# An attention layer with a ternary feed-forward: three stages in a row, and the same work interleaved by attention slot

### What is the reference?

```python
qkv = einsum('bsi,oi->bso', x, W_qkv); Q, K, V = to_heads(split(qkv, 3))
Q, K = apply_rope(Q), apply_rope(K)
attn = softmax(where(causal, Q @ K.T / sqrt(64), -inf))
x = layernorm(x + (attn @ V) @ W_o.T)
s = max(act_scale, 1e-5)
x_dq = clip(round(x / s), -127, 127) * s
x = layernorm(x + x_dq @ (ternary_weight - 1).T + bias)
```

### What does the change do?

The projections are cut into items of one 128x512 product over 1024 inputs, and a chunk's Q comes from the first 256 columns of the same loaded x: the key tiles are reordered so that the core's own rows lead in each chunk. The items of slot 0 (chunks 0 and 1, 40 items) run first. While slot s is in attention, the 40 items of slot s+1 are spread over its units, each share of an item's 8 steps issued between the scores of unit u and the values of unit u-2; in slot 3 it is the first 55 of 80 pieces of the output stage (O: product with W_o, T: transpose, F: ternary product), and the other 25 follow the attention. PSUM now holds two scores tensors, one pAV and one pSM (before two of each), and two banks pX for projections and output pieces; VectorE copies pAV to SBUF (avs) at each iteration's end. Key and value buffers go from three to two, exponential buffers from three to four. The value evictions and the two layer norms' scalings move from ScalarE to VectorE; the ternary weights are converted on GpSimd at the beginning of slot 3. Queries are 512 rows of a slot as before, the units' edges are regrouped with the same widths.

The core of the diff:

```diff
 def build_nc():
...
-    x_ownT = ap(nc.dram_tensor("x_ownT", [4, 128, 8, 512], F32, kind="ExternalInput"))
...
-                for i in range(1, NJOB):
-                    for q in range(4):
-                        kq_tile(i, q)
-                        if i < NKJOB:
-                            v_tile(i, q)
...
-            k_run = [sbp(f"k_run{i}", [128, 4096], BF16) for i in range(3)]
-            v_run = [sbp(f"v_run{i}", [128, NKT * 128], BF16) for i in range(3)]
-            exp_b = [sbp(f"exp_b{i}", [128, 1024], BF16) for i in range(3)]
-            pAV = [psp(f"pAV{i}", [128, 512], F32) for i in range(2)]
-            pSM = [psp(f"pSM{i}", [128, 512], F32) for i in range(2)]
...
-                for g in range(NT):
-                    ffn(g)
-                    if g + 1 < NT:
-                        xq_transpose(g + 1)
-                    if g + 3 < NT:
-                        o_proj(g + 3)
...
+        k_run = [sb(f"k_run{i}", [128, 4096], BF16) for i in range(2)]
+        v_run = [sb(f"v_run{i}", [128, NKT * 128], BF16) for i in range(2)]
+        exp_b = [sb(f"exp_b{i}", [128, 1024], BF16) for i in range(4)]
+        avs = [sb(f"avs{i}", [128, 512], F32) for i in range(2)]
+        pAV = ps("pAV", [128, 512], F32)
+        pSM = ps("pSM", [128, 512], F32)
+        pX = [ps(f"pX{i}", [128, 512], F32) for i in range(2)]
...
+ITEMS = [("K", c, q, e) for q in range(4) for c in range(2) for e in range(2)]
+ITEMS += [("V", c, i, h) for h in range(2) for c in range(2) for i in range(4)]
+ITEMS += [("Q", c, q, 0) for q in range(4) for c in range(2)]
+for _s in range(1, NSLOT):
+    _a, _b = 2 * _s, 2 * _s + 1
+    for q in range(4):
+        ITEMS += [("K", _a, q, 0), ("K", _a, q, 1), ("Q", _a, q, 0)]
+    ITEMS += [("V", _a, i, h) for i in range(4) for h in range(2)]
+    ITEMS += [("K", _b, 0, 0), ("K", _b, 0, 1), ("Q", _b, 0, 0)]
+    ITEMS += [("V", _b, i, h) for i in range(4) for h in range(2)]
+    for q in range(1, 4):
+        ITEMS += [("K", _b, q, 0), ("K", _b, q, 1), ("Q", _b, q, 0)]
+NITEM, NP0 = len(ITEMS), 40
...
+FITEMS = [("O", 0, 0), ("O", 0, 1), ("O", 1, 0), ("O", 1, 1)]
+for _g in range(10):
+    FITEMS += [("T", _g, 0), ("O", _g + 2, 0), ("F", _g, 0), ("F", _g, 1), ("O", _g + 2, 1)]
+FITEMS += [("T", 10, 0)]
+NF0 = len(FITEMS)
+FITEMS += [("F", 10, 0), ("F", 10, 1), ("T", 11, 0), ("O", 12, 0), ("F", 11, 0), ("F", 11, 1), ("O", 12, 1),
+           ("O", 13, 0), ("O", 13, 1), ("T", 12, 0), ("O", 14, 0), ("F", 12, 0), ("F", 12, 1), ("O", 14, 1),
+           ("T", 13, 0), ("O", 15, 0), ("F", 13, 0), ("F", 13, 1), ("O", 15, 1),
+           ("T", 14, 0), ("F", 14, 0), ("F", 14, 1), ("T", 15, 0), ("F", 15, 0), ("F", 15, 1)]
+NF = len(FITEMS)
...
+def spread(first, units, weight):
+    n_items, us, w = units
+    tot, acc, done, plan = float(sum(w)), 0.0, 0, {}
+    for u, x in zip(us, w):
+        acc += x
+        upto = int(round(acc / tot * n_items * 8))
+        parts = []
+        while done < upto:
+            k, lo = divmod(done, 8)
+            hi = min(8, lo + upto - done)
+            parts.append((first + k, lo, hi))
+            done += hi - lo
+        plan[u] = parts
+    return plan
+def unit_weight(u):
+    return 2.0 if UNIT[u][1] == 2 and u >= U0[8] else 1.0
+FILL, ENDS = {}, {}
+for _s in range(NSLOT - 1):
+    _us = list(range(U0[8 * _s] if _s else U0[1], U0[8 * _s + 8]))
+    FILL.update(spread(40 * (_s + 1), (40, _us, [unit_weight(u) for u in _us]), None))
+for _u, _p in FILL.items():
+    ENDS[_u] = [n for n, lo, hi in _p if hi == 8]
+_us = list(range(ULATE + 16, NUNIT))
+FFILL = spread(0, (NF0, _us, [unit_weight(u) for u in _us]), None)
...
+        def values(te, u):
+            it, n = UNIT[u]
+            bi, nu = it % 2, NU[ITERS[it][0]]
+            if n == 0:
+                te.wait_ge(s_vr[bi], 16 * (it // 2 + 1))
+                if it >= 1:
+                    te.wait_ge(s_avs, it)
+                    te.wait_ge(s_ln, it)
+            if n >= nu - 6:
+                te.wait_ge(s_mask, 6 * it + n - (nu - 6) + 1)
+            else:
...
+        def av_out(v, it):
+            v.wait_ge(s_av, U0[it + 1])
+            if it >= 2:
+                v.wait_ge(s_an, it - 1)
+            v.tensor_copy(avs[it % 2][:], pAV[:]).then_inc(s_avs, 1)
...
+                wload(w_k[0], wkT[0], s_wk[0])
+                xload(0)
+                csload(0)
+                xload(1)
+                csload(1)
+                for q in range(1, 4):
+                    wload(w_k[q], wkT[q], s_wk[q])
+                for h in range(2):
+                    wload(w_v[h], wvT[h], s_wv[h])
+                for q in range(4):
+                    wload(w_q[q], wqT[q], s_wq[q])
+                for e in range(2):
+                    g.dma_start(out=maskb[:, e * 256:(e + 1) * 256].rearrange("p (a c) -> p a c", a=2),
+                                in_=masks).then_inc(s_maskb, 16)
+                g.dma_start(out=identb[:], in_=identm).then_inc(s_ident, 16)
+                xload(2)
+                csload(2)
+                xload(3)
+                csload(3)
+                wload(w_oT, woT, s_oT)
...
+            def sp_early(sy):
...
+                for n in range(NP0):
+                    stores(n)
+                    if ITEMS[n] == ("Q", 1, 0, 0):
+                        loads(sy, 0)
+                loads(sy, 1)
+                for u in range(ULATE + 4):
+                    it, k = UNIT[u]
+                    for n in ENDS.get(u - 3, []):
+                        stores(n)
+                    if k == 2 and it >= 1 and u < ULATE:
+                        loads(sy, it + 1)
...
+            def proj_part(te, n, lo, hi):
+                kind, c, q, x = ITEMS[n]
+                if lo == 0:
+                    if n >= 2 and isv[n - 2]:
+                        te.wait_ge(s_ve, NV[n - 1])
+                    elif n >= 2:
...
+                    elif kind == "Q":
+                        e = ic // 4
+                        for k in (2 * (ic % 4), 2 * (ic % 4) + 1):
+                            m = te.matmul(bank[:, e * 256:(e + 1) * 256],
+                                          w_q[q][:, k * 256 + e * 128:k * 256 + (e + 1) * 128],
+                                          x_T[c % 2][:, k * 512:k * 512 + 256],
+                                          start=(k == 0), stop=(k == 7), skip_group_check=True)
...
+            def pe_early(te):
...
+                for n in range(NP0):
+                    proj_part(te, n, 0, 8)
+                te.wait_ge(s_ones, 1)
+                te.wait_ge(s_bc, 2)
+                for u in range(ULATE):
+                    scores(te, u)
+                    for n, lo, hi in FILL.get(u, []):
+                        proj_part(te, n, lo, hi)
+                    if u >= LAG:
+                        values(te, u - LAG)
...
+            def act_early(sc):
...
+                for n in range(NP0):
+                    if not isv[n]:
+                        raw_copy(n)
+                for u in range(ULATE):
+                    it, k = UNIT[u]
+                    exp_unit(sc, u)
+                    for n in ENDS.get(u - 1, []):
+                        if not isv[n]:
+                            raw_copy(n)
+                    if k == 1 and it >= 1:
+                        sums_ln(sc, it - 1)
+                    if k == 3 and it >= 1:
...
+            def dve_early(v):
...
+                for n in range(NP0):
+                    if isv[n]:
+                        v_copy(v, n)
+                    elif n in ROPES:
+                        rope(v, n)
+                v.wait_ge(s_maskb, 32)
+                for u in range(ULATE):
+                    it, k = UNIT[u]
+                    mask_unit(v, u)
+                    for n in ENDS.get(u - 1, []):
+                        if isv[n]:
+                            v_copy(v, n)
+                    if k == 1 and it >= 1:
+                        av_out(v, it - 1)
+                    for n in ENDS.get(u - 2, []):
+                        if n in ROPES:
+                            rope(v, n)
+                    if k == 4 and it >= 1:
+                        pair_out(v, it - 1, attn[ITERS[it - 1][0]])
...
+            def pe_late(te):
...
+                def out_part(f, lo, hi):
+                    kind, g, h = FITEMS[f]
+                    bank = pX[f % 2]
+                    if lo == 0 and f >= 2:
+                        te.wait_ge(s_fev, f - 1)
+                    if lo == 0 and kind == "O":
+                        te.wait_ge(s_an, 8 * (g // 4 + 1))
+                    if lo == 0 and kind == "T":
+                        te.wait_ge(s_xq, g + 1)
+                    if lo == 0 and kind == "F":
+                        te.wait_ge(s_wfT, 8)
+                        te.wait_ge(s_fev, FI[("T", g, 0)] + 1)
...
+                for u in range(ULATE, NUNIT + LAG):
+                    if u < NUNIT:
+                        scores(te, u)
```

(149 more changed lines are left out.)

906 lines of the change are left out of this document (373 added, 533 removed).

### What did one profiled run look like?

The page is one execution under the profiler, slowest core; times in us unless marked ns, Lnnn a source line. Parts: engine busy times, 40 slices in busy tenths (PEclk is TensorE's granted clock), DMA queues, the critical chain, the costliest instruction groups (busy, mean ns, idle before and its releaser), DMA issues.

```text
span 1131.4 us, 17808 instructions; the slowest of 8 cores (1120.8 to 1131.4 us)
## 1 busy us (share of the span) xinstructions
PE 950.6 (84%) x5800; PEld 351.3 (31%) x5800; DVE 285.1 (25%) x651; ACT 728.4 (64%) x915; POOL 49.0 (4%) x62
## 2 busy tenths in 40 slices
PE   5699999999847787788888888889988887688884
PEld 2244444444312222222222222222222223233331
DVE  1112432224612211111110110000000002466663
ACT  1133333332246688889899988999999994355554
POOL 2010022230000000000000000000000000000000
PEclk9899999999966699999999999999999998799997
DMA  9789666668552422333233224223223002033331
GB/s 138 142 145 197 161 159 158 164 162 177 140 110 71 105 84 85 84 89 95 61 97 86 61 80 121 56 65 77 80 80 79 1 1 75 22 106 96 112 112 75
DMA packets 51324, 113.53 MB, mean 100 GB/s; under 512 B 7075, under 2 KB 34979, under 8 KB 47268
## 3 DMA queue, kind: packets, MB, share of 16 engines
q1 hardware_dynamic: 44036, 88.11, 27.1%
q0 software_dynamic: 7200, 24.28, 13.6%
HBM read 107.29 MB, written 29.36 MB: 121 GB/s over the span
## 4 chain that ended last, share of the span: by engine, by line
PE 65%; ACT 13%; issue 10%; DVE 6%; DMA 4%; DVEq 0%; ACTq 0%; POOL 0%; SPq 0%; POOLq 0%
PE pSC L411 16%; PE pAV L431 15%; PE pKQ L236 13%; PE pC L251 10%; PE pSM L436 9%; ACT exp_b L467 9%; DMA w_v<-wvT 3%; ACT sq L619 2%; PE pF L592 1%; DVE exp_b L500 1%; DVE y L682 1%; DVE uf L705 1%; DVE uf L708 1%; ACT recb L456 1%; PE pO L569 1%
## 5 line engine op out<-in xcount | busy, mean ns | idle before, releaser
L467 ACT ACTIVATE exp_b<-pSC 128x1024 bf16<-128x1024 f32 (+1 forms) x576 | 514.4, 1012 | 69.8 <-PE pSC L411 69.1
L411 PE MATMUL pSC<-q_run,k_run 64*128 64x512 bf16 (+3 forms) x1280 | 221.7, 363 | 76.3 <-ACT exp_b L467 63.4
L431 PE MATMUL pAV<-exp_b,v_run 128*64 128x512 bf16 (+3 forms) x1280 | 240.0, 378 | 32.6 <-DVE exp_b L500 29.8
L436 PE MATMUL pSM<-exp_b,ones_v 128*64 128x512 bf16 (+3 forms) x1280 | 228.4, 360 | 0.0
L411 PEld LDWEIGHTS pSC<-q_run,k_run 64*128 64x128 bf16 x1280 | 66.2, 94 | 306.1 <-issue 303.5
L273 ACT CAST kraw<-pKQ 128x1024 bf16<-128x1024 f32 x48 | 48.6, 1012 | 127.7 <-PE pKQ L236 113.9
L431 PEld LDWEIGHTS pAV<-exp_b,v_run 128*64 128x64 bf16 x1280 | 75.2, 108 | 164.8 <-issue 159.3
L236 PE MATMUL pKQ<-x_T,w_k 128*128 128x512 bf16 x512 | 118.0, 385 | 9.5 <-DMA x_T<-x_kvT 9.5
L251 PE MATMUL pC<-w_v,x_T 128*128 128x512 bf16 x512 | 118.2, 385 | 8.7 <-DMA w_v<-wvT 8.7
L494 DVE TENSOR_TENSOR exp_b<-exp_b,maskb 128x256 bf16<-128x256 bf16 x128 | 37.4, 292 | 326.5 <-ACT exp_b L467 326.5
L592 PE MATMUL pF<-w_fT,xqT 128*128 128x512 bf16 x256 | 62.8, 402 | 37.5 <-DVE xqT L720 37.5
(11 more groups left out here) (69 smaller groups left out, 435.6 us busy)
## 6 DMA issues: line engine op xcount, KB each, us to landing
x_T<-x_kvT POOLq DMA_DIRECT2D x8, 1024.0 KB, 10.9
k_scr<-krot SPq DMA_DIRECT2D x32, 256.0 KB, 5.3
v_scr<-v_stg SPq DMA_DIRECT2D x8, 1024.0 KB, 6.2
k_run<-k_scr SPq DMA_DIRECT2D x32, 256.0 KB, 4.7
v_run<-v_scr SPq DMA_DIRECT2D x8, 1024.0 KB, 7.2
xo<-x_own SPq DMA_DIRECT2D x16, 512.0 KB, 5.4
out<-yout SPq DMA_DIRECT2D x16, 512.0 KB, 3.6
k_run<-k_scr SPq DMA_DIRECT2D x32, 192.0 KB, 4.1
```

The costliest lines, as they stand in the source:

```text
L411: m = te.matmul(pSC[u % 2][:, e * 512 + off:e * 512 + off + nc_], k_run[bi][r, t * 128:(t + 1) * 128], q_run[bi][r, c0:512], start=True, s ...
L431: te.matmul(pAV[it % 2][hh * 64:(hh + 1) * 64, c0:512], v_run[bi][:, t * 128 + hh * 64:t * 128 + (hh + 1) * 64], exp_b[u % 3][:, hh * 512 ...
L436: m = te.matmul(pSM[it % 2][hh * 64:(hh + 1) * 64, c0:512], ones_v[:], exp_b[u % 3][:, hh * 512 + off:hh * 512 + off + nc_], tile_position ...
L467: sc.activation(exp_b[u % 3][:].rearrange("p (e c) -> p e c", e=2)[:, :, 0:w], pSC[u % 2][:].rearrange("p (e c) -> p e c", e=2)[:, :, 0:w] ...
```

### What were the times without the change?

| | before |
|---|---|
| median of 3 runs | 1133.04 us (1130.69 to 1158.92) |
| profiled execution: its own time / span | 1132.9 us / 1131.4 us (core 3) |
| spans of the 8 cores | 1120.8 to 1131.4 us |
| granted TensorE clock, mean of each core | 0.949 to 0.963 |
| PE busy | 950.6 us (84%), 5800 matmuls |
| ACT busy | 728.4 us (64%) |
| DVE busy | 285.1 us (25%) |
| POOL busy | 49.0 us (4%) |
| chain of waits | PE 65%, ACT 13%, issue 10%, DVE 6%, DMA 4% |

### Faster or slower?

New time over old: 1.0169, so slower.

| | before | after |
|---|---|---|
| median | 1133.84 us (4 runs) | 1151.82 us (1150.23 to 1154.22, 4 runs) |
| ratio after to before | | 1.0169, 95% interval 1.0144 to 1.0194 |
| span of the profiled execution, slowest core | 1131.4 us | 1150.4 us (core 7; others 1136.4 and more) |
| PE busy | 950.6 us (84%) | 996.0 us (87%) |
| ACT / DVE busy | 728.4 / 285.1 us | 678.4 / 382.8 us |

A forecast was written before the change was run, and what follows sets the result against it. TensorE was taken to bound every slot. Slot 0's projections with handover and first iteration (104 us), slots 0 to 3 (104, 168, 229, 309) and the remaining output stage (46) summed to 960 us; the forecast was 955 us, range 905 to 1015.

The forecast's parts named there:

- TensorE bounds every filled slot: Attention slots with filling: TensorE sets the pace in every slot, with ScalarE and VectorE gaining work but staying below it.
- A third change of shape costs 0.1 us a unit: Filled attention units: switching matmul shape a third time costs TensorE about 0.1 us more in each unit.
- the sum: Whole kernel: stage times of 104, 104, 168, 229, 309 and 46 us, together 960 us.
- Slot 0's filled units at 0.83 us and the filling: Attention slot 0: 42 units at 0.83 us plus 69 us of filling, 104 us.
- The strongest way to the other side: 570 filled units each wait some 0.4 us for a pX eviction or pAV: about 1165 us; chance of slower 0.02.
- 104 us for slot 0's projections, the handover and the first iteration: Before and entering attention: 69 us of matmuls, 21 us idle, 14 us for handover and first iteration without filling.
- 46 us for the rest of the output stage: After attention: about 194 matmuls and transposes at the old pace of 4.2 a us, 46 us.
- The slow clock at attention's beginning goes: Start of attention: the slow-clock beginning seen before the change disappears; no size given.

### Why was the prediction wrong?

It said 955 us (905 to 1015), faster by 16%, and the kernel takes 1151.82 us, 1.7% slower than before.

**The main cause.** The overlap had little idle time of TensorE to fill, and it paid for nearly all that it filled. TensorE was busy 84% of the time before; its records show 170 us of idle time in 1127. The change left it 145 us idle, but its busy time rose by 45 us (950.6 to 996.0 us on the two pages) for the same products.

In attention slots 1 to 3 the change removed 51 us of idle time, and some 19 us more of waiting too short to count as idle (an estimate). It put 647 changes of matmul shape in, at 0.1 us each. So these slots, less the 223 us of products moved into them (the filling), went only from 545.0 to 537.3 us. That each change costs this was shown from both sides. With the same filling split in two pieces a unit, 426 changes more, the three slots took 42.5 us longer and the kernel 1198.16 us. With it gathered in every second unit, 260 changes fewer, they took 12.1 us less, although TensorE then waited 12.3 us more.

What decided the sign was attention slot 0: without its 69 us of filling it went from 71.5 to 120.5 us. Two edits that move no product took 40.8 us of this away and made the kernel 1116.95 us, 0.9825 of before. One issues the eviction of a finished projection item ahead of the unit's exponential and mask: alone it took 30.5 us from slot 0 (kernel 1123.82 us), and TensorE's waits for evictions there fell from 32.2 to 8.4 us. The other issues the load of W_o later: alone it took 14.1 us (kernel 1143.22 us). With the overlap undone in slot 0 alone the kernel took 1129.64 us, also under before. The output stage, by contrast, gained about 32 us.

**Point by point**, with the stages that the prediction summed to 960 us; its errors add up to 184 us, which is the whole way to 1144, the sum of the stages' medians.

- *TensorE bounds every filled slot.* Right in slots 1 to 3 (busy 174 of 176, 239 of 244, 324 of 342 us). Wrong in slot 0, where it was busy 130 of 195.
- *A third change of shape costs 0.1 us a unit.* The mechanism and the size were right, but the sum did not contain them: it took 0.89, 0.91 and 0.92 us for a unit's own products in slots 1, 2 and 3, no more than the 0.92 us pitch of before. The slots took 0.95, 0.99 and 1.07 us (341.6 less 85 over 240 units in slot 3, where the ternary product's one-row bias matmul changes shape twice more in each of 20 pieces). Worth 7, 15 and 33 us. The 0.92 us was also the pitch of an undisturbed unit: over the whole of slots 1 to 3 a unit took 1.11, 1.03 and 1.00 us before.
- *Slot 0's filled units at 0.83 us and the filling.* It said 104 us for 42 units and they took 152. The strongest way to the other side was named, a wait for the eviction of the projection bank, but as 0.4 us in each of 570 units and as unlikely (and 570 waits of 0.4 us on top of 960 us are 1188 us, not the 1165 it gave). It came in slot 0 alone, nearly each of whose 42 filled units ends one item and begins another: 30 waits, 32.2 us in all, 1.26 us in one of them. Elsewhere a unit holds an eighth to three eighths of an item, but for a few, and the trace shows no such wait. This could have been read in the code: eviction behind the exponential, 7 or 8 steps a unit.
- *104 us for slot 0's projections, the handover and the first iteration.* They took 120.5 and 37.8 us. The sum took 21 us of TensorE's idle time in the start, from the first 50 us of before; in the first 100 us it was busy 65 (before: 79). The trace puts its waits there on loads of x (16.2 us) and on evictions (15.5 us), behind a rotary embedding that waits for the stores of its results. Which part the loads of all weights play, which are now needed within the first 40 items, was not tried. In the first iteration TensorE waited 7.8 us for the first exponential and 6.7 us for a mask, both behind such stores, and 23.2 us for the queries of iteration 1. The sum had 14 us for the handover and this iteration. Worth 54 us, the largest single term.
- *46 us for the rest of the output stage.* It took 73.8 us with TensorE busy 49 of 73. The term was worked out from TensorE's pace over about 194 matmuls and transposes; the trace has 212, worth 4 us at that pace. The rest is a chain through VectorE for five tiles (scaling 0.81, rounding 0.75, clipping 0.69, conversion 0.69 us and then transpose, copy, product), with little to run beside it. This was read from the trace, and no run changed it.
- *The slow clock at attention's beginning goes.* It did not: the granted clock was 0.82 in slot 0, and 0.50 from 120 to 160 us. Before, it was 0.72 in slot 0 (326 to 397 us).

The step that failed first is the sum. It took every filled unit at the pace that an unfilled one had before, with the change of shape that the prediction itself names and the waits for evictions at nothing, and the handover with the first iteration at 14 us; and it lacked a bound. A gain of 178 us was forecast where the page showed 16% of the span, 180 us, in which TensorE was not busy: it would have taken all of it, with changes of shape for nothing. Measured were 0.1 us for each of 647 changes in slots 1 to 3, 32 us of waits for evictions in slot 0, and 54 us more than forecast up to the end of the first iteration.

### What carries over to other kernels?

Before interleaving two streams on one engine, write down that engine's idle time in the stages concerned: no more than this can be won by filling it, and each alternation has a price. On TensorE count the changes of matmul shape that the new order makes, and give it filling in long pieces of one shape. Where an in-order engine evicts for the filling, issue the eviction of the finished piece ahead of the work that waits for this step's products, and look for the stage in which the pieces are shortest or the filling densest: there the order shows first (here 30.5 of 1152 us).

### What did the runs show of the hardware?

- A change between 64-row, 64-column and full matmuls costs 0.1 us of TensorE time (0.105 us each over 426 added ones). The weight load is then recorded together with its matmul, not 0.21 us ahead of it as within a shape. The same holds for a one-row bias matmul (0.32 us to and from it instead of 0.216).
- A 32 KB load took 22.2 us while 4 MB (float32 read, 2 MB written) and two x chunks ran on the software queue; the median of the same loads from 400 to 1100 us is 3.7 us. With the 4 MB moved away TensorE's wait for it was 12.6 us instead of 23.3.
- The granted clock stood at the 1.2 GHz level (0.50) through the 40 us in which TensorE was busy 8.4 (120 to 160 us). It was 0.94 in the 20 us before, with TensorE busy 13.7.
